# Self-attention: maxima subtracted by 8 matmuls of 256 columns in place of 32 of 64

## The chip, the cores and the metric

One core of a Trainium2 chip runs the whole program. The metric is the device time in microseconds, the median of the runs.

## The reference, cut to what matters

A decoder layer on 16 sequences of 512 tokens, width 512, float32. Three parts follow each other, each with a residual and a layer norm behind it: a self-attention with a compressive memory, a cross-attention to 77 context tokens, and a feed-forward part with quantized weights. The change lies in the self-attention: 16 heads of 32 channels, segments of 64 tokens. For each segment it computes

```python
scores = jnp.matmul(q, jnp.swapaxes(k, -2, -1)) * inv_sqrt_dk
scores = jnp.where(causal, -jnp.inf, scores)
A_dot = jnp.matmul(jax.nn.softmax(scores, axis=-1), v)
A_s = beta * A_mem + (1.0 - beta) * A_dot      # A_mem is read from the memory M of the earlier segments
V_prev = jnp.matmul(sk, M) / denom_k
M_new = M + jnp.einsum('bhtk,bhtv->bhkv', sk, v - V_prev)
```

A softmax subtracts the maximum of each row of scores ahead of the exponential.

## The kernel before, in words

`self_phase` works on 16 blocks of 512 tokens (one sequence each), and in a block on four tiles of 128 tokens, two segments each. A pass `n` is one tile; there are 64. The matmuls of PE (TensorE) are written out block after block; the other engines loop over pairs of blocks. All orders are written by hand, each engine has its list, and semaphores tie the lists together.

A pass on PE, in order: read the memory for the first segment (`read_memory`, L273), turn the attention output of the pass before (L351), turn the maxima (`turn_top`, L309), a third of the next block's projections (`item`, L259, 12 matmuls of 512 columns each), write the memory (`write_memory`, L287), `flipped_scores` (L320 and L326), the output projection of the pass before (L358), read the memory for the second segment, another projection, `attend` (L337), write the memory again, a projection, turn the keys' features (L345), and the scores of the next pass (L296, L303).

The scores are computed twice. `scores` lays them out with a query on each partition, and the vector engine reduces them to maxima (`peaks`, L598). `flipped_scores` lays them out with a key on each partition, as `attend` needs them; there a maximum belongs to a column, and PE subtracts it. The 64 x 16 maxima of a segment are turned by L309, so that partition `h*32 + f` holds those of head `4f + h`. ACT copies them from PSUM (`top_out`, L440). Then, for each of 4 `f`, 2 segments `g` and 4 `h`, one matmul of 32 rows and 64 columns multiplies them with `pick`, which is -1 in row `f` and 0 elsewhere (L326), and adds the product to the scores of one head. The eight pairs (`g`, `h`) lie on eight places of the array: `h` chooses 32 of 128 rows, `g` one of two halves of the columns.

`flipped_scores` begins with a wait for `top_moved`. Behind it ACT takes the exponential (L448), GpSimd masks, and `attend` follows a projection later. The vector engine's list at the start of a pass: `recall` (L608, L611, L614, L618: what the memory holds for these keys, and the delta), `o_low` (L639, which L358 waits for), `update` of the memory's state (L626), the norm of two passes before, the features of the next pass. L287 waits for the delta.

Of the kernel before, what the change touches and what calls it, by code (L numbers as in the profile page):

```python
# [88 lines left out]
def self_phase(nc, ident, identb, x, x_t, x1, w, beta, NB):  # L89
# [9 lines left out]
    with ExitStack() as ctx:  # L99
# [29 lines left out]
        beta_b, ones_v = sb("beta_b", [P, H]), sb("ones_v", [P, H])  # L129
        tri = sb("tri", [P, P], BF16)  # L130
        causal = sb("causal", [P, S], BF16)
        top, top_t = sb("top", [P, HG, HW]), sb("top_t", [P, P])
        lane, pick = sb("lane", [P, K]), sb("pick", [P, K, S])
        p_t = sb("p_t", [P, 2, HG, K * S])
        a_rec = sb("a_rec", [P, H])
        att = sb("att", [P, 2, D])
# [16 lines left out]
        ITEMS = [(kind, f) for f in range(K) for kind in "qk"] + [("v", t) for t in range(4)]  # L153
        NI = len(ITEMS)
        PER = NI // 4
        CONSTS_POOL, CONSTS_DVE = 6, 12

# [71 lines left out]
        def _(pe):  # L231
# [79 lines left out]
            def flipped_scores(n, u, t):  # L311


                pe.wait_ge(s["top_moved"], n + 1)
                for f in range(K):
                    for g in range(2):
                        cols = slice(t * P + (1 - g) * S, t * P + (2 - g) * S)
                        for h in range(HG):
                            rows = slice(h * HW, (h + 1) * HW)
                            nc.tensor.matmul(score[(1 - g) * S:(2 - g) * S, h, (K + f) * S:(K + f + 1) * S], k_t[u][rows, f, cols], q_t[u][rows, f, cols],  # L320
                                             start=(f == 0), stop=False, skip_group_check=True)
                for f in range(K):
                    for g in range(2):
                        for h in range(HG):
                            rows = slice(h * HW, (h + 1) * HW)
                            mm = nc.tensor.matmul(score[(1 - g) * S:(2 - g) * S, h, (K + f) * S:(K + f + 1) * S], pick[rows, f, :],  # L326
                                                  top_t[rows, g * S:(g + 1) * S], start=False, stop=(f == K - 1), skip_group_check=True)
                mm.then_inc(s["flipped"], 1)

            def attend(n, c, u, t):  # L330
# [78 lines left out]
        @block.scalar  # L409
        def _(act):  # L410
            act.wait_ge(s["beta_loaded"], 16)
            nc.scalar.activation(ones_v[:, :], beta_b[:, :], ACT.Exp).then_inc(s["beta_exp"], 1)
            nc.scalar.activation(beta_b[:, :], beta_b[:, :], ACT.Exp, scale=-1.0).then_inc(s["beta_exp"], 1)

            def x_high(c, u, k):
                if k == 0:
                    act.wait_ge(x_loaded, c * 16 + 16)
                nc.scalar.activation(xt[u][0][:, k, :], x_in[:, k, :], ACT.Copy).then_inc(s["x_hi_done"], 1)

            def item_out(c, u, i, bank):  # L420
                kind, f = ITEMS[i]
                act.wait_ge(s["proj_mm"], c * NI + i + 1)
                src = ring[:, bank, :]
                if kind == "v":
                    ins = nc.scalar.activation(v_n[u][:, f, :, 0:HW], src.rearrange("p (h w) -> p h w", h=H), ACT.Copy)
                else:
                    ins = nc.scalar.activation((q_t if kind == "q" else k_t)[u][:, f, :], src, ACT.Copy)
                ins.then_inc(s["proj_out"], 1)

            def feat_exp(n, c, u, t):  # L430
                if t == 0:
                    act.wait_ge(s["proj_out"], c * NI + 8)
                for j, src in enumerate((q_t[u], k_t[u])):
                    wait(act, s["feat_done"], n * 2 - 1 + j)
                    nc.scalar.activation(f_exp[:, j, :, :], src[:, :, t * P:(t + 1) * P], ACT.Exp).then_inc(s["f_exped"], 1)

            def top_out(n):
                act.wait_ge(s["top_turned"], n + 1)
                wait(act, s["flipped"], n)
                nc.scalar.activation(top_t[:, :], score[:, 0, K * S:K * S + P], ACT.Copy).then_inc(s["top_moved"], 1)  # L440

            def exp(n):

                act.wait_ge(s["flipped"], n + 1)
                wait(act, s["mixed"], n)
                for g in range(2):
                    rows = slice((1 - g) * S, (2 - g) * S)
                    nc.scalar.activation(p_t[rows, g, :, :], score[rows, :, K * S:2 * K * S], ACT.Exp, scale=SCALE).then_inc(s["exped"], 1)  # L448

            def sk_out(n, bank):  # L450
                act.wait_ge(s["sk_turned"], n + 1)
                wait(act, s["mem_written"], n * 2)
                nc.scalar.activation(sk_n[:, :], ring[:, bank, :], ACT.Copy).then_inc(s["sk_moved"], 1)

            def o_high(n, bank):
                act.wait_ge(s["o_turned"], n + 1)
                wait(act, s["y_mm"], n)
                nc.scalar.activation(o_hi[:, :, :], ring[:, bank, :].rearrange("p (k m) -> p k m", k=K), ACT.Copy).then_inc(s["o_hi_done"], 1)

            for k in range(K):  # L460
                x_high(0, 0, k)
            act.wait_ge(s["pool_consts"], CONSTS_POOL)
            for i in range(NI):
                item_out(0, 0, i, i % 2)
                if i == 8:
                    feat_exp(0, 0, 0, 0)
            for k in range(K):
                x_high(1, 1, k)
            sk_out(0, 0)

            def emit(b, u, first, last, more):
                for t in range(4):
                    n = b * 4 + t
                    r = t % 2

                    def item(i):
                        if not last:
                            item_out(b + 1, 1 - u, i, (6 * t + USES[t].index(i)) % 2)

                    if t < 3:  # L480
                        feat_exp(n + 1, b, u, t + 1)
                    elif not last:
                        feat_exp(n + 1, b + 1, 1 - u, 0)
                    top_out(n)
                    if not (first and t == 0):
                        o_high(n - 1, 6 * t % 2)
                    item(PER * t)
                    exp(n)
                    item(PER * t + 1)
                    item(PER * t + 2)  # L490
                    if more:
                        x_high(b + 2, u, t)
                    if not (last and t == 3):
                        sk_out(n + 1, (6 * t + 5) % 2)

            blocks(act, emit)
            o_high(N - 1, 0)

        @block.gpsimd
        def _(pool):  # L500
# [5 lines left out]
                nc.gpsimd.memset(tile[:], 0.0).then_inc(s["pool_consts"], 1)  # L506
            nc.gpsimd.memset(delta[:, :, HW:MW], 1.0).then_inc(s["pool_consts"], 1)
            nc.gpsimd.memset(half[:, :], -0.5).then_inc(s["pool_consts"], 1)

            def reset(b):  # L510
                wait(pool, s["m_updated"], b * 8)
# [46 lines left out]
        def _(dve):  # L558
# [20 lines left out]
            nc.vector.tensor_copy(causal[S:P, :], tri[S:P, S:P]).then_inc(s["consts_done"], 1)  # L579
            nc.vector.tensor_reduce(lane[:, :], ident[:, :].rearrange("p (h w) -> p w h", h=HG)[:, 0:K, :], AX, ALU.max).then_inc(s["consts_done"], 1)  # L580
            dve.wait_ge(s["consts_done"], 11)
            nc.vector.tensor_scalar(pick[:, :, :], lane[:, :].unsqueeze(2).broadcast_to([P, K, S]), -1.0, None, ALU.mult).then_inc(s["consts_done"], 1)
            dve.wait_ge(s["consts_done"], CONSTS_DVE)

            def features(n, u, t, r):
# [17 lines left out]
            def recall(n, g, u, t):  # L603


                i = n * 2 + g
                dve.wait_ge(s["mem_read"], i + 1)
                nc.vector.scalar_tensor_tensor(m_rec[:, g, :].rearrange("p (b h) -> p b h", b=2), mem_h[:, :, :, HW], MEM_EPS,  # L608
                                               gain[:, g, :].rearrange("p (b h) -> p b h", b=2), ALU.add, ALU.mult).then_inc(s["m_gained"], 1)
                dve.wait_ge(s["m_gained"], i + 1)  # L610
                nc.vector.reciprocal(m_rec[:, g, :], m_rec[:, g, :]).then_inc(s["m_recd"], 1)  # L611
                dve.wait_ge(s["m_recd"], i + 1)
                wait(dve, s["a_added"], i - 1)
                nc.vector.tensor_tensor(m_out[:, g, :, :].rearrange("p (b h) w -> p b h w", b=2), mem_h[:, :, :, 0:HW],  # L614
                                        m_rec[:, g, :].rearrange("p (b h) -> p b h", b=2).unsqueeze(3).broadcast_to([P, 2, 8, HW]), ALU.mult).then_inc(s["m_done"], 1)
                dve.wait_ge(s["m_done"], i + 1)
                rows = slice(S, P) if g == 0 else slice(0, S)
                nc.vector.tensor_tensor(delta[rows, :, 0:HW], v_n[u][rows, t, :, 0:HW], m_out[rows, g, :, :], ALU.subtract).then_inc(s["delta_done"], 1)  # L618

            def update(n, g):  # L620

# [43 lines left out]
            def emit(b, u, first, last, more):  # L665
                for t in range(4):
                    n = b * 4 + t
                    r = t % 2
                    recall(n, 0, u, t)
                    if not (first and t == 0):  # L670
                        o_low(n - 1, 0)
                    update(n, 0)
# [1493 lines left out]
```

## Time and profile before

| | us |
|---|---|
| runs | 4167.27, 4181.07, 4182.28; median 4181.07 |
| the profiled execution | 4179.02 |
| its span, first to last instruction | 4177.3 |
| self-attention stage, about | 0 to 1410 of the span |
| PE busy, whole span | 3707.9 |
| granted TensorE clock, mean | 0.946 |

A line of the profile names the engine (PE the matmuls, PEld the weight loads, DVE the vector engine, ACT the scalar engine, POOL GpSimd), the line of the kernel, the output and the inputs, and how many there were. A float32 matmul leaves two records and two weight loads. "Idle before" is the time for which the engine stood ahead of the instruction, and the name behind the arrow is what it waited for; "issue" means that nothing in the profile held it. PEclk is the granted share of TensorE's full clock.

### The profile page before, as it was taken

To read this page: it belongs to the slowest core of one execution; us is meant where nothing else is said; L and a number is where in the kernel's file an instruction comes from. 1 tells how busy PE (TensorE), PEld (TensorE's weight loads), DVE (VectorE), ACT (ScalarE), POOL (GpSimd) and SP (SyncE) were. 2 spreads that over 40 slices of the span, in tenths; PEclk is the share of its full clock that TensorE was granted. 3 is DMA by queue.
4 is the path that set the end of the run, shared out by engine and by line. 5 is a ranking of instruction groups with operands and counts; after the bars stand their busy time and mean duration, and the time that the engine had idled before them with its cause. 6 is when DMAs were issued, how large, how long until landed. Compare 5 with 4: busy or idle time off the path is not lost. (4 is left out here: it accounts for less than half of the span.)

```text
span 4177.3 us, 91103 instructions
## 1 busy us (share of the span) xinstructions
PE 3707.9 (89%) x38672; PEld 3005.0 (72%) x38672; DVE 2640.1 (63%) x4548; ACT 1647.8 (39%) x2002; POOL 729.2 (17%) x598
## 2 busy tenths in 40 slices
PE   6999999999999599999994899997999970199999
PEld 5777777777777477777773788886888850188887
DVE  3666666666666556776678455554666648666666
ACT  3333333333232233333331333443666659833332
POOL 1222222222222211111110000000111200022222
PEclk9999999999999799999996999998999985599999
DMA  2111111111110212222222333333677659855552
GB/s 77 33 39 39 46 38 38 38 48 38 34 36 28 88 51 67 83 69 69 67 71 91 112 138 137 138 135 132 258 264 257 252 226 415 329 210 220 200 216 76
DMA packets 158128, 512.21 MB, mean 123 GB/s; under 512 B 30544, under 2 KB 30544, under 8 KB 129616
## 3 DMA queue, kind: packets, MB, share of 16 engines
q1 hardware_dynamic: 157776, 507.06, 33.5%
q8 instruction: 276, 4.52, 0.4%
q14 instruction: 76, 0.62, 0.0%
HBM read 322.46 MB, written 184.55 MB: 121 GB/s over the span
## 5 line engine op out<-in xcount | busy, mean ns | idle before, releaser
L1826 PE MATMUL dn_acc<-ffn_wd_hi,dn_o_hi 128*128 128x512 f32 x768 | 300.1, 391 | 56.6 <-DVE dn_o_lo L1853 56.6
L1535 PE MATMUL up_acc<-up_xt_hi,ffn_wu_hi 128*128 128x512 f32 x768 | 299.6, 390 | 24.2 <-DVE up_xt_lo L1588 24.2
L1378 PE MATMUL ga_acc<-ga_xt_hi,ffn_wg_hi 128*128 128x512 f32 x768 | 306.3, 399 | 5.0 <-DVE ga_xt_lo L1429 5.0
L1378 PE MATMUL ga_acc<-ga_xt_hi,ffn_wg_lo 128*128 128x512 f32 x768 | 300.7, 392 | 0.0
L1826 PE MATMUL dn_acc<-ffn_wd_lo,dn_o_hi 128*128 128x512 f32 x768 | 299.8, 390 | 0.0
L1826 PE MATMUL dn_acc<-ffn_wd_hi,dn_o_lo 128*128 128x512 f32 x768 | 299.7, 390 | 0.0
L1378 PE MATMUL ga_acc<-ga_xt_lo,ffn_wg_hi 128*128 128x512 f32 x768 | 299.6, 390 | 0.0
L1535 PE MATMUL up_acc<-up_xt_lo,ffn_wu_hi 128*128 128x512 f32 x768 | 299.4, 390 | 0.0
L1535 PE MATMUL up_acc<-up_xt_hi,ffn_wu_lo 128*128 128x512 f32 x768 | 299.2, 390 | 0.0
L1440 DVE TENSOR_REDUCE ffn_gate_max<-ga_stage 128x1 f32<-128x512 f32 x192 | 131.6, 685 | 261.8 <-ACT ga_stage L1414 261.8
L522 POOL TENSOR_SCALAR_AFFINE_SELECT a_p_t<-a_p_t 128x1024 f32<-128x1024 f32 x128 | 173.5, 1379 | 597.4 <-ACT a_p_t L448 597.4
L1414 ACT ACTIVATE ga_stage<-ga_acc,ffn_xs 128x512 f32<-128x512 f32 x192 | 132.4, 689 | 340.0 <-PE ga_acc L1378 337.9
L534 POOL TENSOR_TENSOR a_att<-a_att,a_m_out 64x512 f32<-64x512 f32 x128 | 163.6, 1278 | 404.1 <-DVE a_att L634 399.1
L1815 ACT ACTIVATE dn_o_hi<-dn_p_int 128x1536 fp32r<-128x1536 int16 x64 | 95.5, 1492 | 340.7 <-PE dn_acc L1826 335.3
L1596 DVE TENSOR_REDUCE ffn_up_top<-up_stage 128x1 f32<-128x512 f32 x192 | 126.7, 681 | 129.2 <-ACT up_stage L1567 129.2
L1826 PEld LDWEIGHTS dn_acc<-ffn_wd_hi,dn_o_hi 128*128 128x128 f32 x768 | 144.8, 189 | 87.1 <-DVE dn_o_lo L1853 57.0
L1567 ACT ACTIVATE up_stage<-up_acc,ffn_xs 128x512 f32<-128x512 f32 x192 | 132.5, 690 | 187.6 <-PE up_acc L1535 174.6
L1836 POOL TENSOR_TENSOR dn_rstd<-dn_var,dn_half 128x1 f32<-128x1 f32 x64 | 124.7, 1948 | 413.7 <-DVE dn_var L1867 413.7
L1535 PEld LDWEIGHTS up_acc<-up_xt_hi,ffn_wu_hi 128*128 128x128 f32 x768 | 144.5, 188 | 54.8 <-DVE up_xt_lo L1588 24.6
L448 ACT ACTIVATE a_p_t<-a_score 64x1024 f32<-64x1024 f32 x128 | 130.8, 1022 | 128.9 <-PE a_score L326 127.3
L1078 DVE TENSOR_REDUCE x_top<-x_score 128x4 f32<-128x308 f32 x128 | 55.2, 473 | 189.4 <-PE x_score L891 189.3
L626 DVE TENSOR_TENSOR a_state<-a_mem,a_state 32x132 f32<-32x132 f32 x512 | 148.8, 291 | 40.1 <-PE a_mem L287 34.9
(284 smaller groups left out, 9616.5 us busy)
## 6 DMA issues: line engine op xcount, KB each, us to landing
gate<-ga_stage SPq DMA_DIRECT2D x48, 1024.0 KB, 3.9
up_g_in<-gate SPq DMA_DIRECT2D x48, 1024.0 KB, 7.0
up<-up_stage SPq DMA_DIRECT2D x48, 1024.0 KB, 4.8
ffn_u_in<-up SPq DMA_DIRECT2D x48, 1024.0 KB, 19.5
ffn_u_in<-up SPq DMA_DIRECT2D x14, 3072.0 KB, 10.7
silu<-up_h_int SPq DMA_DIRECT2D x48, 512.0 KB, 2.6
ffn_h_in<-silu SPq DMA_DIRECT2D x48, 512.0 KB, 19.7
ffn_h_in<-silu SPq DMA_DIRECT2D x14, 1536.0 KB, 6.8
```

Of the source, the lines that this page charges most:

```text
L448: nc.scalar.activation(p_t[rows, g, :, :], score[rows, :, K * S:2 * K * S], ACT.Exp, scale=SCALE).then_inc(s["exped"], 1)
L522: nc.gpsimd.affine_select(out=keys, in_=keys, compare_op=ALU.is_ge, fill=0.0, base=(1 - g) * S, pattern=[[0, HG * K], [1, S]], channel_mul ...
L534: nc.gpsimd.tensor_tensor(att[rows, r, :], att[rows, r, :], m_out[rows, g, :, :].rearrange("p h w -> p (h w)"), ALU.add).then_inc(s["a_add ...
L626: ins = nc.vector.tensor_tensor(old, mem[rows, 0, 0:K * MW].rearrange("p (f w) -> p f w", f=K), old, ALU.add)
L1378: mm = nc.tensor.matmul(acc[:, n % 6, :], w[:, k, j * P:(j + 1) * P], x[:, k, :], start=(k == 0 and m == 0), stop=(k == K - 1 and m == 2))
L1414: nc.scalar.activation(stage[:, j // 4, j % 4, :], acc[:, n % 6, :], ACT.Copy, scale=xs[:, 1:2]).then_inc(evacuated, 1)
L1440: nc.vector.tensor_reduce(gate_max[:, n:n + 1], stage[:, j // 4, j % 4, :], AX, ALU.max)
L1535: mm = nc.tensor.matmul(acc[:, n % 8, :], w[:, k, j * P:(j + 1) * P], x[:, k, :], start=(k == 0 and m == 0), stop=(k == K - 1 and m == 2))
L1567: nc.scalar.activation(stage[:, i % 4, j, :], acc[:, n % 8, :], ACT.Copy, scale=xs[:, 1:2]).then_inc(evacuated, 1)
L1596: nc.vector.tensor_reduce(up_top[:, n:n + 1], stage[:, i % 4, j, :], AX, ALU.max, apply_absolute_value=True).then_inc(topped, 1)
L1826: mm = nc.tensor.matmul(acc[:, n % 4, :], o[:, n % 2, j, :], w[:, j, :], start=(j == 0 and m == 0), stop=(j == J - 1 and m == 2))
L1836: nc.gpsimd.tensor_tensor(rstd[:, n % 2, :], var[:, n % 2, :], half[:, :], ALU.pow).then_inc(s["powed"], 1)
```

## The change

The matmuls that subtract the maxima take all four `f` of a head group at once. For that, the turned maxima are spread out: a tile of 128 x 4 x 128 holds for each `f` the turned maxima times -1 in the rows that belong to `f`, and 0 in the others. A matmul of 32 rows with a stationary operand of ones and 256 moving columns then adds them to the scores of four heads. The vector engine makes the spread tile in one operation out of PSUM, right after `recall` of the first segment and ahead of `o_low`; ACT's copy goes. The constant `pick` goes, and `minus` (128 x 4, vector engine) and `ones` (128 x 64, GpSimd) come.

```diff
-        top, top_t = sb("top", [P, HG, HW]), sb("top_t", [P, P])
-        lane, pick = sb("lane", [P, K]), sb("pick", [P, K, S])
+        top, top_t = sb("top", [P, HG, HW]), sb("top_t", [P, K, P])
+        lane, minus, ones = sb("lane", [P, K]), sb("minus", [P, K]), sb("ones", [P, S])
...
-        CONSTS_POOL, CONSTS_DVE = 6, 12
+        CONSTS_POOL, CONSTS_DVE = 7, 12
...  PE, flipped_scores (the 32 matmuls of scores above stay)
-                for f in range(K):
-                    for g in range(2):
-                        for h in range(HG):
-                            rows = slice(h * HW, (h + 1) * HW)
-                            mm = nc.tensor.matmul(score[(1 - g) * S:(2 - g) * S, h, (K + f) * S:(K + f + 1) * S], pick[rows, f, :],
-                                                  top_t[rows, g * S:(g + 1) * S], start=False, stop=(f == K - 1), skip_group_check=True)
+                for g in range(2):
+                    for h in range(HG):
+                        rows = slice(h * HW, (h + 1) * HW)
+                        mm = nc.tensor.matmul(score[(1 - g) * S:(2 - g) * S, h, K * S:2 * K * S], ones[rows, :],
+                                              top_t[rows, :, g * S:(g + 1) * S], start=False, stop=True, skip_group_check=True)
                 mm.then_inc(s["flipped"], 1)
...  ACT
-            def top_out(n):
-                act.wait_ge(s["top_turned"], n + 1)
-                wait(act, s["flipped"], n)
-                nc.scalar.activation(top_t[:, :], score[:, 0, K * S:K * S + P], ACT.Copy).then_inc(s["top_moved"], 1)
...
-                    top_out(n)
...  GpSimd, constants
+            nc.gpsimd.memset(ones[:, :], 1.0).then_inc(s["pool_consts"], 1)
...  vector engine, constants
-            nc.vector.tensor_scalar(pick[:, :, :], lane[:, :].unsqueeze(2).broadcast_to([P, K, S]), -1.0, None, ALU.mult).then_inc(s["consts_done"], 1)
+            nc.vector.tensor_scalar(minus[:, :], lane[:, :], -1.0, None, ALU.mult).then_inc(s["consts_done"], 1)
...  vector engine
+            def spread(n):
+                dve.wait_ge(s["top_turned"], n + 1)
+                wait(dve, s["flipped"], n)
+                nc.vector.tensor_tensor(top_t[:, :, :], score[:, 0, K * S:K * S + P].unsqueeze(1).broadcast_to([P, K, P]),
+                                        minus[:, :].unsqueeze(2).broadcast_to([P, K, P]), ALU.mult).then_inc(s["top_moved"], 1)
...
                     recall(n, 0, u, t)
+                    spread(n)
                     if not (first and t == 0):
                         o_low(n - 1, 0)
```

## Rows read from the trace of the kernel before

**Rows 1.** The page, part 1: busy us and share of the span of each engine.
```profile
PE 3707.9 (89%) x38672; PEld 3005.0 (72%) x38672; DVE 2640.1 (63%) x4548; ACT 1647.8 (39%) x2002; POOL 729.2 (17%) x598
```

**Rows 2.** Windows: us, busy us of PE, PEld, DVE, ACT, POOL; PEclk, DMA, GB/s
```profile
818.30:838.76 20.46, 20.46 (x416) 16.67 (x414) 14.22 (x31) 6.65 (x11) 6.58 (x6) 1.00 0.08 28
796.22:818.30 22.08, 20.72 (x416) 16.81 (x415) 13.28 (x31) 6.64 (x11) 5.36 (x5) 1.00 0.09 27
156.80:182.19 25.39, 22.54 (x415) 17.87 (x414) 13.28 (x31) 6.64 (x11) 5.35 (x5) 0.93 0.20 65
...
1205.61:1229.74 24.13, 22.27 (x416) 17.75 (x415) 13.28 (x31) 6.64 (x11) 5.35 (x5) 0.93 0.08 24
94.26:1353.78 1259.52, 1224.38 (x24369) 992.18 (x24368) 816.24 (x1768) 390.00 (x645) 352.28 (x310) 0.99 0.12 38
...
0.00:1410.00 1410.00, 1329.56 (x26306) 1077.95 (x26308) 888.75 (x1915) 434.37 (x710) 380.97 (x346) 0.99 0.13 41
```

**Rows 3.** Waits of the self-attention stage: total us, times, longest us.
```profile
PE a_score L326 <- issue: 28.4, 19, 2.7
PE a_ring L358 <- issue: 3.5, 3, 1.9
PE a_mem L287 <- DVE a_delta L618: 9.1, 11, 1.6
```

**Rows 4.** Timeline, pass at 796: start us, us, engine, line, idle before.
```profile
800.30 0.71 PE L326 MATMUL a_score<-a_top_t,a_pick 32*64 32x64 f32 x42
802.37 0.45 PE L326 MATMUL a_score<-a_top_t,a_pick 32*64 32x64 f32 x20 [1.36 <-issue]
```

**Rows 5.** DMA view, 799 to 804 in 40 slices, then 0 to 1410: packets, MB.
```profile
DMA  0000060000000000000000000007898960004000
q8 instruction: 2, 0.03, 2.7%
...
q8 instruction: 207, 3.39, 1.0%
```

**Rows 6.** Timeline of PE round the changed lines, pass at 818, no gap.
```profile
821.27 0.46 PE L287 MATMUL a_mem<-a_delta,a_sk_n 64*32 64x33 f32 x32
...
823.18 0.50 PE L358 MATMUL a_ring<-a_wo_hi,a_o_hi 128*128 128x512 f32 x1
...
823.52 0.39 PE L358 MATMUL a_ring<-a_wo_hi,a_o_lo 128*128 128x512 f32 x1
823.75 0.39 PE L358 MATMUL a_ring<-a_wo_lo,a_o_hi 128*128 128x512 f32 x1
```

**Rows 7.** Timeline of PE: the other dense runs of a pass.
```profile
809.71 2.06 PE L337 MATMUL a_score<-a_v_n,a_p_t 128*64 128x33 f32 x64
...
815.91 0.91 PE L303 MATMUL a_score<-a_k_t,a_q_t 32*64 32x64 f32 x64
```

**Rows 8.** Timeline of PE in windows of 60 ns, and L273 whole.
```profile
816.75 0.33 PE L273 MATMUL a_mem<-a_state,a_feat 128*64 128x132 f32 x2
...
816.75 1.12 PE L273 MATMUL a_mem<-a_state,a_feat 128*64 128x132 f32 x16
...
821.66 0.31 PE L320 MATMUL a_score<-a_q_t,a_k_t 32*64 32x64 f32 x8
```

**Rows 9.** Timeline of the vector engine and ACT, pass at 818.
```profile
816.86 1.23 DVE L598 TENSOR_REDUCE a_top<-a_score 128x16 f32<-128x1024 f32 x1 [1.46 <-PE a_score L303]
...
818.61 0.28 ACT L440 ACTIVATE a_top_t<-a_score 128x128 f32<-128x128 f32 x1 [0.82 <-PE a_score L309]
...
819.18 0.69 DVE L614 TENSOR_TENSOR a_m_out<-a_mem,a_m_rec 128x512 f32<-128x512 f32 x1
...
819.90 0.69 DVE L618 TENSOR_TENSOR a_delta<-a_v_n,a_m_out 64x512 f32<-64x512 f32 x1
```

**Rows 10.** Timeline of the last pass, where PE waits for the delta.
```profile
1402.73 0.69 DVE L618 TENSOR_TENSOR a_delta<-a_v_n,a_m_out 64x512 f32<-64x512 f32 x1
...
1403.57 0.46 PE L287 MATMUL a_mem<-a_delta,a_sk_n 64*32 64x33 f32 x32 [1.58 <-DVE a_delta L618]
```

## The prediction

> **What bounds the kernel now.** I read the page first, then the windows of single passes, then the waits, then the timeline round the changed lines. The page says that the tensor engine is busy for 89% of the span [rows 1], but that is a mean over six stages. The change lies in the self-attention stage alone, about 1,410 us with 64 equal passes. In a pass without any gap, 20.46 us from one transpose of the maxima (L309) to the next, PE is busy for all 20.46 us, and the vector engine for 14.22, ACT for 6.65, GpSimd for 6.58 [rows 2]. So a pass is as long as its list of matmuls, and what PE saves is saved in full until another engine becomes late.
>
> Not every pass takes 20.46 us. The one at 796 takes 22.08 and the one at 1205 takes 24.13 [rows 2]. The waits say what stands there: "issue", that is, PE waited for nothing the profile shows, 28.4 us at L326 in 19 places and 3.5 us at L358 in 3 [rows 3]. L326 is the line that the change removes. The timeline shows one such gap in the middle of a run of equal matmuls, at 801.01 to 802.37, where no semaphore can stand [rows 4].
>
> I take these gaps for instruction fetch. In the first 1,410 us 26,306 matmuls and 26,308 weight loads ran [rows 2], and the instruction queue brought 207 packets of together 3.39 MB [rows 5]: one packet for each 254 instructions. In the window from 799 to 804 one instruction packet starts in the sixth of 40 slices, at about 799.6 us [rows 5], and the matmuls resume 2.7 us later [rows 4]. Now count the short instructions: L287 has 32 matmul records, L320 and L326 have 64 each, each with its weight load, so 2 x 160 = 320 instructions run from 821.27 to 823.18, in 1.9 us [rows 6] (the number of L326 in [rows 4], of the like L303 in [rows 7]). A whole packet of 254 is used up in about 1.5 us there, less than the 2.7 us that a packet takes. The other dense run of a pass, L337 with the second L287, has 2 x 96 = 192 instructions in about 2.06 + 0.39 us [rows 6, 7] and no PE gap of this kind.
>
> The Trainium skill ("Runtime: NRT & Kernel Launch", section "Instruction fetch mechanics") agrees on blocks of 256 instructions of 16 KiB, but it also says that fetching is hidden, because the sequencer dispatches more slowly than blocks are filled. By that the gaps would not be fetches. The trace shows 22 gaps just where most short instructions stand, so I go by the trace and keep the other as a rival.
>
> **What the gaps cost.** Idle time 28.4 + 3.5 = 31.9 us. A pass with a gap also has PE busy for longer: 20.72 in place of 20.46 [rows 2], 0.26 us for emptying and refilling, 22 times: 5.7 us. In six passes the granted clock falls right after the gap, to a mean of 0.93, which over 24 us is 3.3 us at the lower level, 1.2 GHz, and PE is busy for 22.1 to 22.5 us (first and last of the six in [rows 2]); in the one at 1205 that is 22.27 - 20.72 = 1.5 us more, six times 9 us. Sum 46.6 us. A check: the 59 passes from 94.26 to 1353.78 take 1,259.52 us [rows 2] and at 20.46 would take 1,207.1, an excess of 52.4, which holds this and the small waits at the blocks' starts.
>
> **Part 1, the matmuls.** Removed per pass: 32 matmuls of 64 columns, 64 records and 64 weight loads. Added: 8 of 256 columns, 16 records and 16 loads (each float32 matmul leaves two records). The columns streamed are the same, so only overhead can be saved. Price of the old group: 64 records of the same shape alone take 0.84 us (L303, 815.91 until L273 starts at 816.75 [rows 7, 8]); L320 with L326 take 1.52 us (821.66 to 823.18 [rows 6, 8]); L326 adds 0.68 us.
>
> Price of the new group: no row shows a matmul of 32 rows and 256 columns. The nearest is L273, 132 columns on two column halves of the array. Its 16 records start in pairs, and the seven pairs after the first take 1.12 - 0.33 = 0.79 us, 0.113 us each [rows 8]. So a float32 record streams 132 columns in 0.113 us, 256 in 0.219, and two halves stream side by side. That four row groups by two halves run side by side is shown by L320: its first eight records, one on each of the eight places, end within 0.31 us, less than the first pair of L273 [rows 8]. The eight new matmuls sit on these eight places, one each, two records one after the other: 2 x 0.219 = 0.44 us. That is the low end; with a weight load that is not hidden it is 0.5. The high end is four at a time, 16 x 0.219 / 4 = 0.88. I take 0.49 (nearest to the L320 row): 0.19 us saved, x64 = 12 us. Ends: +0.24 and -0.20 us a pass, 15 us saved or 13 lost.
>
> **Part 2, the gaps.** The dense run shrinks from 320 instructions to 64 + 128 + 32 = 224, less than one packet of 254. The other 30 come from a projection of 12 matmuls on either side, which start 0.23 us apart [rows 6], 0.115 us an instruction: 3.4 us. A packet then lasts 1.7 + 3.4 = 5.1 us against 2.7. So the gaps should go, and the falls of the clock with them. The longest gap, 2.7 us [rows 3], is in the first pass, and the fifth (156.80) idles for 25.39 - 22.54 = 2.85 us and loses clock too [rows 2]. There the other engines start their programs, so a packet may be late for another reason; I count these 7 us by half. Removed: 46.6 - 3.6 = 43 us.
>
> **Part 3, the vector engine's new step.** Spreading is one operation of 128x512 float32 with a source in PSUM and one operand repeated. L614 has that form: 0.69 us [rows 9]. It comes after the delta (L618) and ahead of L639. In an ordinary pass: delta ends 820.59 [rows 9], spread 820.62 to 821.31. From the end of a delta to a waiting PE takes 0.15 us (1403.42 to 1403.57 [rows 10]), so L320 could start at 821.46; it starts at 821.66. The slack is 0.2 us, and the step is hidden by the projection (L259) and L287 ahead of it. Behind it on its queue stands L639, which is as long and would end at 822.0; L358 needs it at about 823.0. The state's update comes after it, and its reader on PE after L358. Of the 20.46 us the vector engine is idle for 6, waiting for PE, so the delay does not reach the next pass. Where PE already waits for the delta (11 times in the stage [rows 3]) there is no cover: 0.03 + 0.69 + 0.15 us against the 0.15 + 0.39 us from the delta's end to L320 [rows 6, 10], 0.33 us, together 4 us. Its bounds are the copy that it replaces, 0.28 us, and the reduction L598, 1.23 us [rows 9]; by the one nothing changes in an ordinary pass, by the second each pass would wait 0.3 us, 20 us. I take L614's 0.69, which has its shape.
>
> **Part 4, the rest, at nothing.** ACT loses a copy of 0.28 us a pass [rows 9], but is busy for a third of the pass. The constants change by a fill of 64 columns on GpSimd and a smaller product on the vector engine, while PE still projects the first block.
>
> **Sum.** 4179.0 (the profiled execution; median of the runs 4181.1) - 43 - 12 + 4 = 4128 us.
>
> **Rivals.** *Four at a time* (the halves of one row group share their stream): 4179 - 43 + 13 + 4 = 4153 us. For it: no row has eight streams as long. Against: the pairs of L273.
>
> *Half of the gaps stay or move* (a packet that is late for another reason): 4179 - 22 - 12 + 4 = 4149 us. A spread step of 1.23 us comes to the same, 4179 - 43 - 12 + 4 + 20 = 4148 us, and is counted with it. For it: the gaps last from 0.4 to 2.7 us, so packets are not equally late. Against: 192 instructions in a row never waited.
>
> *The gaps are no fetches* and stay, at other lines: 4179 - 12 + 4 = 4171 us. For it: the profile gives no releaser. Against: all 22 stand at the end of the densest run or right behind it.
>
> *Slower: records run strictly in order.* The two records of one matmul need the same place of the array. If the second holds up everything behind it, only neighbours overlap, and the group takes 8 x 0.219 + 0.219 = 1.97 us, 1.29 more than now, x64 = 83 us; with the gaps gone 4179 - 43 + 83 + 4 = 4223 us. It decides once a record streams for longer than the distance between issues, so it would bite at 256 columns harder than at 64. Against: the first eight records of L320 start together, and in order only neighbours could. The Trainium skill ("TensorE: Matmul & The Clock Gate", Part 3) states this order, that matmuls start and end strictly as issued; the eight records of L320 speak against it for records on different places.
>
> **How the numbers follow.** Less than 0.5% (21 us) a measurement can't tell from no change. Chances: forecast 0.65 (its own range 4112 to 4142), four at a time 0.09, half of the gaps 0.11, no fetches 0.08, in order 0.07. The first three are faster by over 0.5%, 0.85, of which I leave 0.02 to no change; no fetches counts as no change, and 0.01 of in order, which could end within 0.5%, together 0.11; slower 0.06. The range reaches from all gaps gone with the cheapest group (4179 - 47 - 15 = 4117, less 7 for rows that I misjudge) to 4160, past four at a time and half of the gaps.
>
> **What would show it.** After the change the pass without a gap should take about 20.27 us; the PE waits for issue at the new line and L358 should be near 0 (two at most), with no half clock between 100 and 1,350 us; the new group should end within 0.5 us after L320's last records; the vector engine's step should take 0.69 us and no PE wait for it should show in ordinary passes. If the pass takes 20.6 us, it is four at a time; if 21.7, the strict order; if waits for issue of over 15 us stay, the gaps were not what I took them for.

## The result and the profile after

The changed kernel takes 4121.2 us (median of four runs, 4115.1 to 4125.5), the kernel before 4181.7 (four runs, 4167.3 to 4184.2): a ratio of 0.986, interval 0.984 to 0.989. Its profiled execution took 4123.1 us, 56 less than that of before. The forecast was 4128.

The page of the changed kernel, part 1, against [rows 1]:

```profile
PE 3683.5 (89%) x35600; PEld 2968.7 (72%) x35600; DVE 2686.9 (65%) x4612; ACT 1637.3 (40%) x1938; POOL 751.6 (18%) x599
```

PE has 3,072 matmul records less (48 in each of 64 passes), the vector engine 64 instructions more, ACT 64 less. The shares have hardly moved; a share over the whole span would not have shown what happened.

Windows of the changed kernel, with the columns of [rows 2]: a pass without a wait, the 59 passes that answer to 94.26 to 1353.78, and the stage:

```profile
826.72:846.95 20.23, 20.23 (x369) 16.20 (x366) 14.72 (x32) 6.49 (x10) 6.24 (x5) 1.00 0.09 28
90.50:1295.28 1204.78, 1197.19 (x21538) 955.98 (x21535) 859.88 (x1827) 380.36 (x586) 375.98 (x310) 1.00 0.12 39
0.00:1353.00 1353.00, 1301.38 (x23258) 1038.58 (x23259) 937.69 (x1980) 423.77 (x646) 405.04 (x347) 0.99 0.13 42
```

The pass fell from 20.46 to 20.23 us. The 59 passes fell by 1259.5 - 1204.8 = 54.7 us, and only 59 x 0.23 = 13.6 of that comes from the shorter pass. The rest are the gaps: PE's idle time in these passes was 1259.5 - 1224.4 = 35.1 us and is 7.6, and the emptying, refilling and lower clock that came with the gaps are gone as well. The granted clock of the 59 passes is 1.00 where it was 0.99.

All waits of PE in the stage at the lines that answer to [rows 3] (total us, times, longest); "issue" no longer appears at the subtraction or behind it:

```profile
PE a_mem L287 <- DVE a_delta L612: 10.0, 12, 1.6
PE a_score L320 <- DVE a_top_t L618: 1.4, 8, 0.2
```

The timeline of a pass of the changed kernel, round the changed lines ([rows 6, 9]; L325 is the subtraction, L357 the output projection, L618 the spread, L640 was L639):

```profile
828.29 0.69 DVE L612 TENSOR_TENSOR a_delta<-a_v_n,a_m_out 64x512 f32<-64x512 f32 x1
829.01 0.69 DVE L618 TENSOR_TENSOR a_top_t<-a_score,a_minus 128x512 f32<-128x512 f32 x1
829.62 0.68 DVE L640 TENSOR_TENSOR a_o_lo<-a_ring,a_o_hi 128x512 fp32r<-128x512 f32 x1
...
829.63 0.46 PE L287 MATMUL a_mem<-a_delta,a_sk_n 64*32 64x33 f32 x32
...
830.02 0.85 PE L320 MATMUL a_score<-a_q_t,a_k_t 32*64 32x64 f32 x60
...
830.65 0.39 PE L325 MATMUL a_score<-a_top_t,a_ones 32*64 32x256 f32 x1
830.66 0.22 PE L320 MATMUL a_score<-a_q_t,a_k_t 32*64 32x64 f32 x1
...
830.73 0.72 PE L325 MATMUL a_score<-a_top_t,a_ones 32*64 32x256 f32 x14
...
831.38 0.50 PE L357 MATMUL a_ring<-a_wo_hi,a_o_hi 128*128 128x512 f32 x1
```

The spread ends at 829.70 and L320 starts at 830.02, undelayed. From L320 to the output projection 1.36 us pass in place of 1.52, so the new group costs 1.36 - 0.84 = 0.52 us beside the 0.68 of the old one.

### The profile page after: what moved, and what is told of

Its sections match the earlier page's. It is cut to its first block and busy times, and to the rows that moved or that the text cites. A ratio compares the mean times of both kernels' runs of the same rounds, so it can differ in the third digit from the quotient of the medians.

```text
span 4121.4 us, 84972 instructions
## 1 busy us (share of the span) xinstructions
PE 3683.5 (89%) x35600; PEld 2968.7 (72%) x35600; DVE 2686.9 (65%) x4612; ACT 1637.3 (40%) x1938; POOL 751.6 (18%) x599
## 5 line engine op out<-in xcount | busy, mean ns | idle before, releaser
L516 POOL TENSOR_SCALAR_AFFINE_SELECT a_p_t<-a_p_t 128x1024 f32<-128x1024 f32 x128 | 197.0, 1561 | 555.2 <-ACT a_p_t L442 555.2
L1584 POOL TENSOR_SCALAR up_g_int<-up_g_in,ffn_ms 128x2048 int16<-128x2048 f32 x48 | 96.9, 2020 | 416.0 <-DMA up_g_in<-gate 299.2
L1380 PEld LDWEIGHTS ga_acc<-ga_xt_hi,ffn_wg_hi 128*128 128x128 f32 x768 | 145.0, 189 | 33.7 <-DVE ga_xt_lo L1431 5.4
```

The lines of the kernel that those rows point to most:

```text
L516: nc.gpsimd.affine_select(out=keys, in_=keys, compare_op=ALU.is_ge, fill=0.0, base=(1 - g) * S, pattern=[[0, HG * K], [1, S]], channel_mul ...
L1380: mm = nc.tensor.matmul(acc[:, n % 6, :], w[:, k, j * P:(j + 1) * P], x[:, k, :], start=(k == 0 and m == 0), stop=(k == K - 1 and m == 2))
L1584: nc.gpsimd.tensor_scalar(g_int[:, i % 2, :], g_in[:, i % 2, :], ms[:, 0:1], 1.0, ALU.mult, ALU.mult).then_inc(g_rounded, 1)
```

## The experiments

Theory: most of the gain is gaps in which PE ran out of instructions, since 320 short ones in a row outrun the fetching of a packet of about 256; the rest is the cheaper group. Rivals: the gaps belong to the line, to ACT's copy or to data; records run strictly in order.

**The vector engine's step alone.** The spread stays, the matmuls are 32 again:

```diff
-                for g in range(2):
+                for f in range(K):
+                  for g in range(2):
...
-  score[(1 - g) * S:(2 - g) * S, h, K * S:2 * K * S], ones[rows, :], top_t[rows, :, g * S:(g + 1) * S]
+  score[(1 - g) * S:(2 - g) * S, h, (K + f) * S:(K + f + 1) * S], ones[rows, :], top_t[rows, f, g * S:(g + 1) * S]
```

> The changed kernel with its spread tile, but the subtraction again as 32 matmuls of 64 columns (ones times one f of the spread tile). The vector engine's step stays, the dense run on PE is 320 short instructions again. Theory (gaps are instruction fetch behind a run longer than a packet of about 254; the wide matmuls save 0.15 to 0.23 us a pass by themselves): waits for issue of 25 to 35 us return at the subtraction and the line behind it, a pass without a gap takes 20.4 to 20.5 us, and the time is that of the kernel before within 10 us: 4180 (4170 to 4192). Rival (the gaps hung on ACT's copy or on the way the maxima reached PE): gaps stay away, only the 0.23 us a pass are lost, 4121 + 15 = 4136.

Measured: 4174.2 us, ratio to the kernel before 0.9996 (0.998 to 1.001). The waits are back, nearly as in [rows 3]:

```profile
PE a_score L326 <- issue: 25.3, 17, 2.6
PE a_ring L358 <- issue: 3.2, 3, 1.9
PE a_score L320 <- DVE a_top_t L619: 1.6, 9, 0.2
```

A pass without a gap takes 20.42 us. So the whole gain hangs on the subtraction's matmuls; the spread and the lost copy on ACT are worth nothing by themselves, and cost next to nothing.

**The old instructions, pulled apart.** The kernel before, with the subtraction as a function of its own that is called one step later:

```diff
                     flipped_scores(n, u, t)
...
                         project_o(n - 1, (6 * t + 2) % 2)
+                    subtract_top(n)
```

> The kernel before, with all its instructions and ACT's copy, but the 32 subtraction matmuls stand behind the output projection of the pass before (12 long matmuls) in place of ahead of it. The dense run of 320 falls apart into 192 and 128, with the memory read (32) behind the latter. Theory: nearly all of the 32 us of waits for issue go, and with them the falls of the clock; two more changes between small and full tiles cost 0.1 to 0.2 us a pass: 4181 - 46 + 10 = 4145 (4138 to 4155). Rival (the gaps belong to the line or to the number of instructions in all, not to their density): the gaps stay and the time rises by the 10 us: 4190.

Measured: 4163.5 us, ratio 0.997 (0.995 to 0.998). PE's waits for issue and a pass:

```profile
PE a_score L328 <- issue: 2.7, 1, 2.7
PE a_score L320 <- issue: 2.3, 1, 2.3
PE a_ring L360 <- issue: 0.8, 1, 0.8
```

A window of the same kernel, one pass without a gap:

```profile
114.61:135.40 20.79, 20.70 (x414) 16.76 (x415) 13.27 (x31) 6.65 (x11) 5.90 (x5) 1.00 0.08 28
```

The gaps fell from 31.9 us to 5.8 with every instruction still there: density makes most of them, as the theory says. Three are left, in the passes 0, 8 and 20, in or behind runs of 192 instructions and less. The time missed its range: the kernel before took 4173.2 us beside it, so the gain was 10 us and not 36, because the price of the move was set too low. A pass without a gap takes 20.6 to 20.8 us, up to 0.3 more and not 0.1 to 0.2; pass 20 with its gap takes 26.0; and in the last block, where no projection stands ahead of `attend`, PE waits 11.5 us in its four passes for the mask, which now starts later:

```profile
PE a_score L339 <- POOL a_p_t L525: 11.5, 4, 3.0
```

**The same program, shifted.** 64 small matmuls run at the start, where PE is idle:

```diff
+            for i in range(64):
+                nc.tensor.matmul(ring[0:S, 0, 0:S], identb[0:HW, 0:S], identb[0:HW, 0:S], start=True, stop=True, skip_group_check=True)
             for i in range(NI):
```

> The kernel before with 64 small matmuls (128 PE instructions with their weight loads) ahead of everything, where PE is idle anyway. Nothing else changes. Theory (a gap stands where a packet of 256 instructions ends inside the dense run; a pass has 832 PE instructions, so the place in the packet moves by 64 from pass to pass and comes round every four): the 128 extra instructions move the gaps by two passes. In the kernel before they stand in the passes 0, 3, 4, 7, 11, 14, 15, 18, 19, 22, 26, 30, 34, 38, 41, 42, 45, 46, 49, 50, 53 and 57; now they should stand two passes away, as 5, 9, 13, 16, 20, 24, 28, 32, 36, 40, 44, 48, with about the same number (18 to 24) and the same time, 4170 to 4190. Rival (no packets: the gaps hang on the data, the DMA transfers or the other engines): the same passes as before.

The passes 11 and 13 of the kernel before:

```profile
306.72:328.79 22.07, 20.64 (x415) 16.73 (x414) 13.28 (x31) 6.64 (x11) 5.89 (x6) 1.00 0.07 26
350.34:370.80 20.46, 20.46 (x415) 16.66 (x414) 14.22 (x31) 6.65 (x11) 6.04 (x5) 1.00 0.08 28
```

And of the shifted one:

```profile
301.01:321.47 20.46, 20.46 (x415) 16.67 (x414) 14.21 (x32) 6.65 (x11) 6.58 (x6) 1.00 0.09 28
343.45:365.29 21.84, 20.67 (x415) 16.70 (x414) 13.27 (x32) 6.64 (x11) 5.35 (x5) 1.00 0.08 27
```

The gap of pass 11 is gone and stands in pass 13. In all, the shifted program has gaps at these two lines in 1, 5, 9, 12, 13, 16, 17, 20, 24, 28, 32, 36, 40, 43, 44, 47, 51, 52, 55, 59, 60, 61 and 62: eleven of the twelve that were named are there (48 is not), and not one is a pass that had a gap at these lines before. Eighteen of the 22 old gaps have their like exactly two passes later. One more, of 1.7 us, stands at L273 in pass 0.

The traces hold a sharper proof. Count the records of PE, matmuls and weight loads, that started ahead of a gap. In the kernel before they are 705 for the first, 3,265 for the second and 29,121 for that of [rows 4]: multiples of 256, plus 193. So it is for all 22 gaps, for all 24 of the shifted program, and for the 26 gaps put down to "issue" in the stage of the other kernels here. And in all 72 PE resumes 1.2 to 1.6 us after the transfer of an instruction packet has ended. So a gap stands where a packet ends.

The one run took 4203.6 us, above the expected 4190. Ten of its gaps fall into passes that begin a block (16 to 60), last 1.8 to 2.5 us, and eight of them are followed by a fall of the clock; with a single run, what this adds to the time stays a reading.

**The spread later**, behind `o_low`:

```diff
                     recall(n, 0, u, t)
-                    spread(n)
                     if not (first and t == 0):
                         o_low(n - 1, 0)
+                    spread(n)
```

> The changed kernel with the vector engine's spread behind o_low in place of ahead of it, that is 0.69 us later. Theory (the step is hidden with a slack of about 0.2 us, and is on the path beyond that): PE waits at L320 for 0.4 to 0.5 us in nearly every pass, the pass takes 20.65 to 20.75 us, 4121 + 60 x 0.45 = 4148 (4140 to 4155). Rival (there is room for more, the wait is absorbed by the projection behind): 4121.

Measured: 4144.4 us, ratio 0.991 (0.988 to 0.995). The wait is there, in 50 passes:

```profile
PE a_score L320 <- DVE a_top_t L618: 17.1, 50, 0.8
```

The timeline of one of these passes:

```profile
115.25 0.68 DVE L618 TENSOR_TENSOR a_top_t<-a_score,a_minus 128x512 f32<-128x512 f32 x1
...
115.99 0.85 PE L320 MATMUL a_score<-a_q_t,a_k_t 32*64 32x64 f32 x60 [0.18 <-DVE a_top_t L618]
```

It costs 0.24 to 0.34 us a pass and not 0.45: a waiting L320 starts 0.06 us after the spread's end, where 0.15 had been read from L287, and the swap moves the spread by 829.62 - 829.01 = 0.61 us, not 0.69. So the changed kernel's slack is 830.02 - 829.70 - 0.06 = 0.26 us, the wait 0.61 - 0.26 = 0.35, and its step is hidden only where it stands. The time lies in the expected range although the pass does not, since one gap is back, in pass 0, at the subtraction itself, though the dense run has only 224 instructions, as in the changed kernel (PE's wait, then the timeline):

```profile
PE a_score L325 <- issue: 2.4, 1, 2.4
78.44 0.67 PE L325 MATMUL a_score<-a_top_t,a_ones 32*64 32x256 f32 x10 [2.41 <-issue]
```

**Without the subtraction**, to price the group:

```diff
-                for g in range(2):
-                    for h in range(HG):
-                        ...
-                        mm = nc.tensor.matmul(..., ones[rows, :], top_t[rows, :, g * S:(g + 1) * S], ...)
```

> The changed kernel without the eight subtraction matmuls; maxima, turn and spread stay. The exponential is then taken of the scores themselves. It prices the new group: by the timeline of the changed kernel (L320 to the output projection 1.36 us, 64 records of that shape alone 0.84 us) 0.52 us a pass, so a pass of 19.7 us and 4121 - 62 x 0.52 = 4089 (4085 to 4095). If the group were hidden in part behind L320, it would be less, 4095 to 4110.

Measured: 4090.6 us, ratio 0.978 (0.977 to 0.980), and a pass:

```profile
168.63:188.33 19.70, 19.70 (x352) 15.99 (x350) 15.66 (x32) 6.48 (x10) 5.56 (x5) 1.00 0.08 29
```

20.23 - 19.70 = 0.53 us: nothing of the group is hidden; what it costs, the pass costs.

**Two halves on the same place:**

```diff
+                        for half in range(2):
-  score[(1 - g) * S:(2 - g) * S, h, K * S:2 * K * S], ones[rows, :], top_t[rows, :, g * S:(g + 1) * S]
+  score[(1 - g) * S:(2 - g) * S, h, (K + 2 * half) * S:(K + 2 * half + 2) * S], ones[rows, :], top_t[rows, 2 * half:2 * half + 2, g * S:(g + 1) * S]
```

> The changed kernel with each subtraction matmul cut into two of 128 columns that follow each other on the same place of the array; columns and sums are the same, records 32 in place of 16, the dense run 256 instructions. Theory (records wait only for their own place; eight places run side by side): a pass takes 20.2 to 20.3 us, a few gaps at most, 4121 (4115 to 4130). Rival (records strictly in the order of issue): only the last record of a place overlaps with the first of the next, 8 x 3 x 0.109 + 0.109 = 2.7 us a group against 0.52, 4121 + 140 = 4261.

Measured: 4143.9 us, ratio 0.991 (0.989 to 0.993). An ordinary pass, and pass 4 with one of its two gaps (the other, of 0.7 us, is in pass 62):

```profile
177.34:197.69 20.35, 20.35 (x383) 16.55 (x382) 14.72 (x33) 6.47 (x10) 6.13 (x5) 1.00 0.10 28
...
150.70:177.34 26.64, 23.55 (x383) 18.61 (x382) 13.87 (x33) 6.46 (x10) 5.36 (x5) 0.87 0.19 62
```

Strict order would have cost 140 us and is excluded. But the time lies 14 us above the expected range, as the halves are not free: 0.12 us a pass, 7 us, and two gaps, of which that in pass 4 costs some 6 us with a fall of the clock to a mean of 0.87. The cause of the rest of the 23 us is not shown. Dense runs of 320 instructions had 22 gaps (20 with the vector engine's step alone), of 256 two, and of 224 none in the changed kernel and one with the late spread. So a shorter run has fewer gaps, but no length seen here is safe from them.

**A version that beats both.** Spread tile and ones in bfloat16:

```diff
-        top, top_t = sb("top", [P, HG, HW]), sb("top_t", [P, K, P])
-        ... ones = ... sb("ones", [P, S])
+        top, top_t = sb("top", [P, HG, HW]), sb("top_t", [P, K, P], BF16)
+        ... ones = ... sb("ones", [P, S], BF16)
```

> The changed kernel with the spread tile and the ones in bfloat16, so that each subtraction leaves one record in place of two and streams a column in half the time. What is subtracted is the maximum rounded to bfloat16, the same for all keys of a query, so it cancels in the softmax. Theory (the new group is bound by two records of 256 columns on each of eight places, 0.44 us of its 0.52): a group takes about 0.2 us, the pass 19.9 to 19.95, 4121 - 60 x 0.3 = 4102 (4097 to 4108). Rival (the group is bound by something else, as the writes to PSUM or the change between tiles): under 0.1 us a pass, 4115 to 4121.

Measured: 4101.2 us, ratio to the kernel before 0.981 (0.978 to 0.984). The windows of a pass:

```profile
88.99:108.89 19.90, 19.90 (x359) 16.06 (x358) 14.39 (x31) 6.49 (x10) 6.22 (x5) 1.00 0.01 3
```

Its timeline round the group:

```profile
92.40 0.85 PE L320 MATMUL a_score<-a_q_t,a_k_t 32*64 32x64 f32 x60
...
93.04 0.27 PE L325 MATMUL a_score<-a_top_t,a_ones 32*64 32x256 bf16 x1
...
93.36 0.50 PE L357 MATMUL a_ring<-a_wo_hi,a_o_hi 128*128 128x512 f32 x1
```

L320 to the output projection takes 0.96 us, so the group costs 0.12 in place of 0.52. The pass keeps 0.33 of this 0.40: it is 0.20 us longer than the one without the subtraction, as was expected, for the projection behind the group takes 2.99 us in place of 2.95. So the new group was bound by its float32 records. Whether by their number or by their length, the run doesn't tell: a matmul in bfloat16 leaves one in place of two (35,088 records of PE in place of 35,600), and a shorter one (0.27 us in place of 0.39).

## Why the prediction was right

*PE alone bounds the pass.* Right: what the group saved or cost came out of the pass to within 0.07 us, in the four experiments that changed its matmuls.

*The gaps, 43 us of 46.6.* Right in kind, and a little low: all 22 went, also the two that I had counted by half. The 22 passes with a gap became 46.7 us shorter beyond the 0.23 of every pass, so the full sum would have been nearer. The time from a packet's start to the matmul that waited for it, 2.7 us in the one place that I read, was 2.1 to 2.9 in the 22. In the changed kernel, from pass 1 on, each packet had landed at least 2.3 us before PE started its first instruction, where 1.2 to 1.6 would do.

But the two, in the passes 0 and 4, do have another cause, as I suspected. There PE had taken 7.3 and 5.2 us for the 256 instructions ahead of the gap, longer than a packet needs, and yet the packet's transfer began only at 76.09 and 162.06, when PE had already stopped. In the 2 us ahead of it the DMA engines were full of data (last but one column), and so they were with the late spread (third line):

```profile
74.09:76.09 2.00, 1.62 (x104) 1.24 (x102) 1.19 (x5) 0.60 (x1) 0.00 (x0) 1.00 1.00 384
160.06:162.06 2.00, 1.66 (x112) 1.31 (x110) 1.22 (x5) 0.60 (x1) 0.00 (x0) 1.00 0.92 352
73.93:75.93 2.00, 2.00 (x104) 1.25 (x103) 1.06 (x4) 0.60 (x1) 0.00 (x0) 1.00 1.00 386
```

A packet that is late like this leaves a gap in shorter runs too: pulled apart in the passes 0 and 20, with halves in pass 4. That the data hold the packet up is a reading; no run took them away. That the changed kernel's execution has no such gap in pass 0 was luck in part: the packet's transfer began at 74.87, and the clock had fallen to the lower level (0.50) just ahead of the dense run, so PE reached the packet's end later:

```profile
72.87:74.87 2.00, 2.00 (x6) 1.54 (x5) 0.72 (x2) 0.00 (x0) 0.00 (x0) 0.50 1.07 409
```

*The matmuls, 12 us.* The pass became 0.23 us shorter, 62 x 0.23 = 14 us. The group itself saved 0.16 and not 0.19, since it costs 0.52 (I took 0.49). The other 0.07 us had no step in the sum: the 12 matmuls of the output projection behind it take 2.95 us in place of 2.99, and the stretch ahead of it 0.02 to 0.03 less. The reason is not shown.

*The spread, 0.69 us, hidden, with 4 us of waits.* The duration was right (0.69). PE waits for it for 1.4 us in all, in 8 places. Five passes that begin a block (12, 20, 28, 36 and 44) became longer in spite of the cheaper group, and lie 2.0 us in all above what it alone would give, as PE waits longer there for the delta (10.0 us in the stage against 9.1) and then for the spread. The last three passes, without a projection for cover, became 1.8 us longer, but 1.5 of that stands in pass 61, in which the granted clock fell only in the changed kernel (before, after):

```profile
1370.17:1385.36 15.19, 12.57 (x378) 10.14 (x378) 13.48 (x30) 4.45 (x7) 6.01 (x5) 1.00 0.12 38
1311.65:1328.32 16.67, 13.81 (x329) 10.62 (x330) 14.02 (x31) 4.24 (x7) 6.07 (x5) 0.90 0.10 34
```

*The sum.* -56 us in the profiled executions against the -51 that were forecast; the gaps make 3.7 us of the difference, the matmuls 2. Of the rivals, four at a time would have shown a pass of 20.6 us, the strict order 21.7. That the gaps are no fetches is refuted by the count modulo 256 and by the shifted program. "192 instructions in a row never waited" held for the kernel before only. No half clock was to show between 100 and 1,350 us; it shows from 1298 on, in the last block, which now begins at 1295, and nowhere between 100 and 1,295. What the runs don't show is how late a packet can get behind data.

## What to carry to other kernels

Idle time that is put down to "issue", in the middle of a run of equal small matmuls, can be an engine that outruns its instruction fetch. Compare the instructions in a row with the size of a packet (instructions run, over packets of the instruction queue). Count the instructions up to each gap: if the counts leave the same rest when divided by the packet's size, the gaps are fetches. Shifting the program by half a packet then has to move them. Fewer and wider matmuls pay twice in such a place. Long matmuls between the short ones take most of the gaps away too, but here the move cost back more than half of it. Where a term cancels later, as a maximum in a softmax, give it the cheapest type.

## What was not expected of the hardware

A gap could cost twice its length, since the granted clock fell right after it in six passes (gaps of 1.5 to 2.6 us; 24.1 us against 22.1 in [rows 2]). An instruction packet could start only after PE had stopped, where the DMA engines were full of data. Later records can start ahead of earlier ones: a record of L325 starts at 830.65 and one of L320 at 830.66, though all of L320 is issued first. And cutting eight matmuls in two on the same place cost 0.12 us, although the columns stayed the same.
